# Next group's first layers before the second iteration's control blocks, its routing masks inside the first of them, and two sets of masked rows

### Which function is being tuned?

```python
x = x + layernorm(attention(layernorm(x)))
x = x + layernorm(ffn(layernorm(x)))

def ffn(xf):                                   # D = 1024, E = 8 experts, K = 2, H = 64
    logits = gelu(xf @ router_w1 + router_b1) @ router_w2 + router_b2
    topk_p, topk_i = top_k(softmax(logits), 2); topk_p /= topk_p.sum()
    v, integrated = 0, xf
    for _ in range(2):                         # ITERS
        ctx = concat([integrated, v])
        shared_ctrl = gelu(ctx @ shared_w1 + shared_b1) @ shared_w2 + shared_b2
        x_sh, v_sh = inl(shared_ctrl, integrated, v, mu)
        ctrl = [gelu(ctx @ w1[e] + b1[e]) @ w2[e] + b2[e]   for e in topk_i]
        x_r, v_r = sum over the two experts of topk_p * inl(ctrl, integrated, v, mu)
        x_next, v_next = sw * (x_sh, v_sh) + (1 - sw) * (x_r, v_r)
        halt = sigmoid(gelu(integrated @ halt_w1 + halt_b1) @ halt_w2 + halt_b2)
        integrated += halt * (x_next - integrated); v += halt * (v_next - v)
    return xf + integration_weight * (gelu(integrated @ refine_w1 + refine_b1) @ refine_w2 + refine_b2)

def inl(ctrl, x, v, mu):
    a, b, g = split(ctrl, 3)
    v_next = sigmoid(a) * v - softplus(b) * (x - mu)
    return x + 0.1 * sigmoid(g) * v_next, v_next
```

### What was edited?

On TensorE the A tiles of group g+1 stand behind the C tiles of group g, the router's turn before them, its four mask matmuls among the rounds of block 0 of `part_d` instead of block 1, and the halt logits of g+1 between the blocks. The last flips of a group come after block 0 of the next `part_b`. HL, HG, HS and the expert weights cw1 and cw2 exist twice, and the one-hot rows are copied into HL and HG for each iteration. The order of ScalarE, VectorE and SyncE follows; the ring has 10 slots instead of 12. In the core of the diff below, the changes of numbering and of indices are left out.

```diff
-RING = 12
+RING = 10
...
-    HS = nxt("HS", 256, BF16)
+    HS = [nxt("HS%d" % i, 256, BF16) for i in range(2)]
-    HL = nxt("HL", 1024, BF16)
-    HG = nxt("HG", 1024, BF16)
+    HL = [nxt("HL%d" % i, 1024, BF16) for i in range(2)]
+    HG = [nxt("HG%d" % i, 1024, BF16) for i in range(2)]
...
         def part_b(g, b):
-            if b == 0:
-                t.wait_ge(sem["v_hm"], 10 * g + 6)
-                t.wait_ge(sem["a_g"], tile_no[g, "A", 2] + 1)
             for k in range(6):
-                control(rnd(g, 0, b, k), k % 3, b, 1 + k // 3)
-
-                if g >= 2 and 6 * b + k < 9:
+                if b == 0 and k == 0:
+                    t.wait_ge(sem["a_g"], tile_no[g, "A", 2] + 1)
+                if b == 0 and k == 1:
+                    t.wait_ge(sem["v_hm"], 12 * g + 6)
+                control(rnd(g, 0, b, k), 0, k % 3, b, 1 + k // 3)
+
+                if g >= 2 and 6 * b + k < 8:
                     pieces_f(g - 2, 1, 2 * (6 * b + k), 2)
 
         def part_d(g, b):
-            if b == 0:
-                t.wait_ge(sem["v_hm"], 10 * g + 10)
-                t.wait_ge(sem["a_g"], tile_no[g, "C", 2] + 1)
             for k in range(9):
+                if b == 0 and k == 0:
+                    t.wait_ge(sem["a_g"], tile_no[g, "C", 2] + 1)
+                if b == 0 and k == 1:
+                    t.wait_ge(sem["v_hm"], 12 * g + 12)
                 if k < 3:
-                    control(rnd(g, 1, b, k), k, b, 1)
+                    control(rnd(g, 1, b, k), 1, k, b, 1)
                 else:
-                    control(rnd(g, 1, b, k), (k - 3) // 2, b, 2 if k % 2 == 1 else 0)
-                if g >= 1 and b == 0:
-                    pieces_f(g - 1, 0, 2 * k, 2)
-                if g + 1 < NG and b == 1 and 4 <= k < 8:
-                    route_mask(g + 1, k - 4)
+                    control(rnd(g, 1, b, k), 1, (k - 3) // 2, b, 2 if k % 2 == 1 else 0)
+                if g >= 1 and b == 0 and k >= 2:
+                    pieces_f(g - 1, 0, 2 * (k - 2), 2 if k < 8 else 4)
+                if g + 1 < NG and b == 0 and 1 <= k < 5:
+                    route_mask(g + 1, k - 1)
 
...
         def open_f(g, b):
             t.wait_ge(sem["a_g"], tile_no[g, "E", 15] + 1)
-            if b == 0 and g + 1 < NG:
+            if b == 0 and g + 2 < NG:
+                t.wait_ge(sem["a_g"], tile_no[g + 2, "A", 6] + 1)
+            if b == 0 and g + 2 == NG:
...
         route_tiles(0)
+        part_a(0)
         route_logits(0)
         route_turn(0)
         for i in range(4):
             route_mask(0, i)
+        halt(0, 0)
         for g in range(NG):
-            part_a(g)
+            part_b(g, 0)
             if g >= 1:
                 flip_last(g - 1)
-            part_b(g, 0)
             part_b(g, 1)
+            t.wait_ge(sem["v_cb"], 6 * g + 2)
+            flip(g, "i0", IB[0])
+            flip(g, "v0", VB[0])
             if g >= 1:
                 part_e(g - 1)
-            for b in range(2):
-                t.wait_ge(sem["v_cb"], 6 * g + 2 * b + 2)
-                flip(g, "i%d" % b, IB[b])
-                flip(g, "v%d" % b, VB[b])
+            t.wait_ge(sem["v_cb"], 6 * g + 4)
+            flip(g, "i1", IB[1])
+            flip(g, "v1", VB[1])
             if g + 1 < NG:
                 route_tiles(g + 1)
             for name in ("i1", "v1"):
                 t.wait_ge(sem[left(g, name)[0]], left(g, name)[1])
-            first_layers(g, "C", [intTv[:, kc, :] for kc in range(8)] + [vTv[:, kc, :] for kc in range(8)])
+            rhs = [intTv[:, kc, :] for kc in range(8)] + [vTv[:, kc, :] for kc in range(8)]
+            first_layers(g, "C", rhs, 0, 2)
+            if g + 1 < NG:
+                route_logits(g + 1)
+            first_layers(g, "C", rhs, 2, 7)
             halt(g, 1)
             if g + 1 < NG:
-                route_logits(g + 1)
+                route_turn(g + 1)
+                part_a(g + 1)
             part_d(g, 0)
             if g + 1 < NG:
-                route_turn(g + 1)
+                halt(g + 1, 0)
             part_d(g, 1)
...
-            gelu(tile_no[g, kind, 2], 64, HS[0:64, :], sb1_pp[0:64, :])
+            gelu(tile_no[g, kind, 2], 64, HS["AC".index(kind)][0:64, :], sb1_pp[0:64, :])
+
+            if kind == "A" and g > 0:
+                a.wait_ge(sem["v_hm"], 12 * g)
+            if kind == "C":
+                a.wait_ge(sem["v_hm"], 12 * g + 6)
             for c in range(4):
                 gelu(tile_no[g, kind, 3 + c], 128, HXv[:, c, :], eb1_pp[:, c:c + 1])
...
                 evac(rnd(g, 1, b, k), (0, 1, 2, 3, sa0, 5, sa1, 3, 5)[k], AF.Softplus if k < 3 else AF.Sigmoid)
                 if b == 0 and k == 3:
                     halt(g, 1)
-                if g + 1 < NG and b == 1 and 4 <= k < 8:
-                    route_mask(g + 1, k - 4)
-            if g + 1 < NG and b == 0:
-                route_weight(g + 1)
+                if g + 1 < NG and b == 0 and 1 <= k < 5:
+                    route_mask(g + 1, k - 1)
+                if g + 1 < NG and b == 0 and k == 3:
+                    route_weight(g + 1)
+                if g + 1 < NG and b == 1 and k == 5:
+                    residual_in(g + 1, 0)
 
...
         route_gelu(0)
+        gelus(0, "A")
         route_weight(0)
         for i in range(4):
             route_mask(0, i)
+        residual_in(0, 0)
         for g in range(NG):
-            gelus(g, "A")
-            residual_in(g, 0)
+            part_b(g, 0)
             if g >= 1:
                 empty(g - 1, "j1", intTv[:, :, 128:256], xbank16(g - 1, "j1").rearrange("p (c n) -> p c n", c=8))
-            part_b(g, 0)
             part_b(g, 1)
+            empty(g, "v0", vTv[:, :, 0:128], xbank16(g, "v0").rearrange("p (c n) -> p c n", c=8))
             if g >= 1:
                 part_e(g - 1)
             if g >= 2:
                 finish(2 * (g - 2) + 1)
-            for b in range(2):
-                empty(g, "v%d" % b, vTv[:, :, b * 128:(b + 1) * 128],
-                      xbank16(g, "v%d" % b).rearrange("p (c n) -> p c n", c=8))
+            empty(g, "v1", vTv[:, :, 128:256], xbank16(g, "v1").rearrange("p (c n) -> p c n", c=8))
             if g + 1 < NG:
                 route_gelu(g + 1)
             gelus(g, "C")
+            if g + 1 < NG:
+                gelus(g + 1, "A")
             part_d(g, 0)
             part_d(g, 1)
...
         def masked(g, it):
+
+            if it == 0 and g > 0:
+                v.wait_ge(sem["t_c"], 30 * (g - 1) + 12)
+            if it == 1 and g > 0:
+                v.wait_ge(sem["t_c"], 30 * g)
+            L, G = HLv[it], HGv[it]
+            v.tensor_copy(L[64:72, 3, :], OHT[0:8, 0:256]).then_inc(sem["v_hm"], 1)
+            v.tensor_copy(G[0:8, 0, :], OHT[0:8, 256:512]).then_inc(sem["v_hm"], 1)
             v.wait_ge(sem["a_g"], tile_no[g, "AC"[it], 6] + 1)
             v.wait_ge(sem["a_x"], left(g, "m3")[1])
-            v.tensor_tensor(HLv[:, 0:3, :], HXv[:, 0:3, :], MKv[:, 0:3, 0, :], ALU.mult).then_inc(sem["v_hm"], 1)
-            v.tensor_tensor(HLv[0:64, 3, :], HXv[0:64, 3, :], MKv[0:64, 3, 0, :], ALU.mult) \
-                .then_inc(sem["v_hm"], 1)
-            v.tensor_tensor(HGv[:, 1:4, :], HXv[:, 1:4, :], MKv[:, 1:4, 1, :], ALU.mult).then_inc(sem["v_hm"], 1)
-            v.tensor_tensor(HGv[64:128, 0, :], HXv[64:128, 0, :], MKv[64:128, 0, 1, :], ALU.mult) \
+            v.tensor_tensor(L[:, 0:3, :], HXv[:, 0:3, :], MKv[:, 0:3, 0, :], ALU.mult).then_inc(sem["v_hm"], 1)
+            v.tensor_tensor(L[0:64, 3, :], HXv[0:64, 3, :], MKv[0:64, 3, 0, :], ALU.mult).then_inc(sem["v_hm"], 1)
+            v.tensor_tensor(G[:, 1:4, :], HXv[:, 1:4, :], MKv[:, 1:4, 1, :], ALU.mult).then_inc(sem["v_hm"], 1)
+            v.tensor_tensor(G[64:128, 0, :], HXv[64:128, 0, :], MKv[64:128, 0, 1, :], ALU.mult) \
                 .then_inc(sem["v_hm"], 1)
 
...
         def route_set(g):
             v.wait_ge(sem["a_w"], g + 1)
-            v.tensor_scalar(cw1, wlo, osw_ap, None, ALU.mult)
-            v.drain()
-            v.tensor_scalar(cw2, cw1, -1.0, osw_ap, ALU.mult, ALU.add)
-            if g > 0:
-                v.wait_ge(sem["t_c"], 30 * g)
-            v.tensor_copy(HLv[64:72, 3, :], OHT[0:8, 0:256]).then_inc(sem["v_hm"], 1)
-            v.tensor_copy(HGv[0:8, 0, :], OHT[0:8, 256:512]).then_inc(sem["v_hm"], 1)
+            v.tensor_scalar(cw1[g % 2], wlo, osw_ap, None, ALU.mult)
+            v.drain()
+            v.tensor_scalar(cw2[g % 2], cw1[g % 2], -1.0, osw_ap, ALU.mult, ALU.add)
 
...
         def first(g, b):
...
             v.scalar_tensor_tensor(V1[b], T[8], nh[:, b:b + 1], T[7], ALU.mult, ALU.mult).then_inc(sem["v_k"], 1)
+            if g > 0:
+
+                v.wait_ge(sem["t_x"], pass_no[g - 1, "j%d" % b] + 1)
             v.drain()
             v.tensor_copy(IB[b], XI[b]).then_inc(sem["v_cb"], 1)
             v.tensor_copy(VB[b], V1[b]).then_inc(sem["v_cb"], 1)
...
         route(0)
         route_turn(0)
+        route_set(0)
```

(97 more changed lines are left out.)

### What does the profiler show before the change?

How to read it: one execution, slowest core, us unless ns; L and a number is a source line. 1 busy time by engine, 2 the same in 40 slices (tenths; PEclk the granted TensorE clock), 3 DMA queues, 4 the chain that set the end, 5 groups by cost and what they waited for, 6 DMA issues and landing times. The chain is left out here.

```text
span 2614.9 us, 36563 instructions; the slowest of 8 cores (2607.8 to 2614.9 us)
## 1 busy us (share of the span) xinstructions
PE 2216.5 (85%) x11344; PEld 1036.1 (40%) x11344; DVE 1040.6 (40%) x1427; ACT 1649.4 (63%) x1938; POOL 255.2 (10%) x316
## 2 busy tenths in 40 slices
PE   5999990999999999999998946797888888888875
PEld 3434440333333333333333423353544445454533
DVE  5433651000000000000010735867575758576761
ACT  1343321999999999999999344655454545454541
POOL 1200003200000000000000310001010111111112
PEclk9999995999999999999999978898988888888897
DMA  9943418923322222111110750043444435252546
GB/s 177 160 108 98 130 65 137 105 56 65 70 55 58 53 54 33 30 29 29 30 29 13 230 181 1 25 130 114 138 131 127 131 119 155 96 169 82 169 135 195
DMA packets 239896, 255.69 MB, mean 98 GB/s; under 512 B 145425, under 2 KB 159761, under 8 KB 237666
## 3 DMA queue, kind: packets, MB, share of 16 engines
q1 hardware_dynamic: 191522, 216.15, 30.7%
q0 software_dynamic: 48192, 37.21, 9.0%
HBM read 227.14 MB, written 50.59 MB: 106 GB/s over the span
## 5 line engine op out<-in xcount | busy, mean ns | idle before, releaser
L705 ACT ACTIVATE Ab<-pf 128x1024 bf16<-128x1024 f32 x1024 | 943.5, 1207 | 61.3 <-PE pf L678 60.3
L678 PE MATMUL pf<-Ab,Vb 128*65 128x512 bf16 x2048 | 611.4, 379 | 70.9 <-ACT Ab L705 36.9
L664 PE MATMUL pf<-QTa,KTa 65*128 65x512 bf16 x2048 | 610.3, 379 | 28.5 <-DMA QTa<-C 27.6
L1179 ACT ACTIVATE T<-pf 128x1024 f32<-128x1024 f32 x240 | 242.7, 1023 | 198.1 <-PE pf L1027 99.8
L678 PEld LDWEIGHTS pf<-Ab,Vb 128*65 128x65 bf16 x2048 | 223.3, 110 | 312.2 <-issue 94.2
L722 DVE COPY Osb<-pf 65x1024 f32<-65x1024 f32 x32 | 39.1, 1221 | 677.3 <-PE pf L678 677.3
L664 PEld LDWEIGHTS pf<-QTa,KTa 65*128 65x128 bf16 x2048 | 146.8, 96 | 353.2 <-issue 314.1
L393 PE MATMUL pf<-XnT,wT 128*128 128x512 bf16 x768 | 182.1, 383 | 2.0 <-DVE wT L443 1.1
L1026 PE MATMUL pf<-CW,HL 128*128 128x512 bf16 x480 | 159.1, 448 | 19.0 <-ACT T L1179 19.0
L525 ACT ACTIVATE sqt<-Kst 128x512 bf16<-128x512 bf16 x64 | 40.4, 631 | 171.8 <-DVE Kst L468 171.5
L1090 PE MATMUL pf<-ring,hrT 128*128 128x512 bf16 x512 | 143.5, 409 | 2.0 <-DMA ring<-s_fw 1.5
(11 more groups left out here) (223 smaller groups left out, 2571.2 us busy)
## 6 DMA issues: line engine op xcount, KB each, us to landing
ring<-s_fw SPq DMA_DIRECT2D x384, 256.0 KB, 3.8
xt<-xb SPq DMA_DIRECT2D x32, 512.0 KB, 10.5
s_v<-Vst SPq DMA_DIRECT2D x8, 1040.0 KB, 6.4
Vb<-s_v SPq DMA_DIRECT2D x16, 520.0 KB, 9.9
s_kt<-Kst SPq DMA_DIRECT2D x8, 1024.0 KB, 4.2
KTa<-s_kt SPq DMA_DIRECT2D x16, 512.0 KB, 6.2
rb<-s_rc SPq DMA_DIRECT2D x32, 256.0 KB, 3.8
f2f<-fw SPq DMA_DIRECT2D x16, 512.0 KB, 7.2
```

What stands on the lines that cost most here:

```text
L664: mm = t.matmul(bank(2 * (m % 3) + hf), KTa[bi][0:65, kt * 128:(kt + 1) * 128], QTa[bi][0:65, q0:q0 + 512], start=True, stop=True)
L678: mm = t.matmul(bank(6 + hf)[0:65, :], Vbv[:, kt, :], Abuf[m % 3][:, hf * 512:(hf + 1) * 512], start=kt == 0, stop=kt == 31)
L705: a.activation(out=Abuf[m % 3], in_=bank(2 * (m % 3), 2), func=AF.Exp, scale=0.125) \
L1179: a.activation(out=TS[slot], in_=bank(2 * (r % 2), 2), func=func).then_inc(sem["a_c"], 1)
```

### How fast was the old version?

| what | value |
|---|---|
| median of three runs | 2615.08 us |
| the profiled execution, its own time | 2616.43 us |
| its span in the trace | 2614.9 us |
| PE, DVE, ACT, POOL busy over the span | 85%, 40%, 63%, 10% |
| feed-forward, 2080.77 to 2206.42 us: one group | 125.65 us |
| same, PE, DVE and ACT busy (2079.70 to 2205.30) | 103.7, 86.5, 66.1 us |
| granted TensorE clock there | 0.89 |

### What did the forecast say?

In the feed-forward stage a ring of waits, mostly VectorE's long chain, was taken to bound each group; 11.5 + 2 - 3 = 10.5 us for 7 joins gave 2542 us, 2546 with the shorter ring, 8 in 10 between 2518 and 2588.

### What happened to the run time?

The kernel now needs 2.7% less time.

The kernel after the change takes 2546.5 us (median); beside it the kernel before took 2615.8 us. The ratio is 0.9734, with a 95% interval of 0.9712 to 0.9756: 69 us less. (In the diff above the line `load_residual(g + 1, b)` at the end of SyncE's loop is printed twice; the kernel has it once.)

A forecast was written before the change was run, and what follows sets the result against it.

The forecast's parts named there:

- The join saves 11.5 us: Between two groups, VectorE's 30.2 us to the end of the next `first(g,0)` shrinks by 11.5 us through overlap with `second(g,1)`.
- 2 us per group from TensorE's stall for the router's one-hot rows (OHT): In `second(g,1)`, VectorE's wait of about 2 us behind TensorE's OHT stall goes.
- The A tiles (the next group's first layers) cost 7.3 us and give over half back, 3 us net: Between C tiles and first rounds of D, seven A tiles add 7.3 us; over half returns, net cost 3 us.
- The sum, 10.5 us for each of 7 joins, 73 us: Over all joins: 11.5 + 2 - 3 = 10.5 us each, 73 us for seven, giving 2542 us.
- 4 us for the shorter ring: Whole kernel: the ring cut from 12 slots to 10 was charged 4 us, taking 2542 us to 2546.
- The strongest way to the other side: At joins: refine pieces run dry, ScalarE waits for the residual, A tiles give nothing back; near 2625 us, chance of slower 0.05.

### Why was the prediction right?

The prediction was 2546 us, with 2518 to 2588 as its range, and 2546.5 us was measured. The main cause of the 69 us is this: at the join of two groups of tokens the next group's first control rounds now run while VectorE is still in the last block of the group before, so that VectorE finds its next inputs evacuated. With only these rounds put back behind that block, all other parts of the change in place, the kernel took 0.9988 of the time before, and the change 0.9734. That mechanism was the prediction's, and it holds. That the number fits to 1 us is in part luck: its sum had two errors of 3 to 4 us per join, and they cancel.

In what follows `first` and `second` are VectorE's combining of the first and second iteration, for group g and block 0 or 1; times are of the slowest core's trace, a mean is over the seven periods from one group to the next.

- **The join saves 11.5 us** (30.2 us from the end of `second(g,1)` to the end of the next `first(g,0)`, less 16.1 us for the same operations without waits, less 2.6 us of masked rows that only move). Right in kind, too large: the mean fell from 28.6 to 17.6 us, 11.0 us, of which 2.6 us are the masked rows and 0.65 us a copy of the flipped state, both only moved to other stretches; 7.7 us are saved. The group that was read had the longest join of the seven, 1.6 us over the mean; the copy was left out; and the join is 1.5 us over the 16.1. In the group read it is 1.9 us over, of which 1.75 us are one wait for an evacuation that ScalarE makes late, because it sits 9.4 us on the load of a residual: with that load's use moved to the next block, the join took 16.2 us in each of the seven periods.
- **2 us per group from TensorE's stall for the router's one-hot rows (OHT).** Right: `second(g,1)` with what stands before it takes 26.6 us instead of 26.4 though the 2.6 us of masked rows moved into it, so some 2.5 us were saved. With masks and router's turn moved alone, the kernel before became 13.6 us faster, 2 us per group. TensorE's 35.4 us of waits for it were not the measure.
- **The A tiles (the next group's first layers) cost 7.3 us and give over half back, 3 us net.** Right in kind, too dear by 3.4 us: the stretch in which they now stand (flips, C tiles, A tiles, first rounds) has a mean of 31.0 us instead of 31.4 (over all eight cores 31.1 and 30.9). Where they stand it takes 31.7 us, 0.5 more than before; in the last period, which has none, 26.2 instead of 32.5. What gives their time back is what the prediction named, no pause and matmuls that start warm: on this core the granted clock over the whole stretch is 1.00 with the A tiles in it, and was 0.79 to 0.89 before. With the masks moved alone the stretch, without A tiles, took 27.5 us at a clock of 1.00 and 32.5 us at 0.84; an estimate from these rows is that the A tiles cost 4 us at the full clock, and the clock gives about as much back.
- **The sum, 10.5 us for each of 7 joins, 73 us.** Measured 10.4 us, 73.1 in all: 7.7 where 11.5 was expected, 2.5 for 2, and 0.4 gained where 3 were to be lost. The single periods gained 6.1 us (the first), 9.5 to 10.5 (the next five) and 16.4 (the last); the prediction had one figure for all, and the mean came out by that.
- **4 us for the shorter ring** (the slots for the refine weights, 10 instead of 12). Not shown: the kernel before with ten slots took 1.0006 of its time (0.9994 to 1.0017), not to be told from none. What stands in its place in the traces is a stretch behind the last period that is 3.6 us longer (91.0 to 94.6), and its cause is open; the first period starts 2.8 us earlier.
- **The strongest way to the other side**, a ring that runs dry at the last round of block 0 and ScalarE held by the residual, some 5 us of each such wait paid, 2625 us. Both waits came, 7.4 us on TensorE and 9.4 us on ScalarE at a join, and the price did not: all but 1.75 us lie beside VectorE's chain. With six ring pieces loaded earlier (ratio 0.9727), with the residual scaled later (0.9722), and with both (0.9722), the time stayed within the interval of the change itself.

What the prediction did not see is why nothing more comes from these waits. The one that does reach VectorE, 1.75 us, is removed by scaling the residual later; the dry ring then makes the refine layers' E tiles late and VectorE loses 1.64 us to them. With both removed TensorE is early, idles 2.85 us before the next flip of the state instead of 1.48, and runs what follows at a mean granted clock of 0.72 instead of 1.00, some 1.7 us. The price of the clock is shown: with the overlap undone, the same stretch, with the same 240 matmuls, takes 31.66 us in a period where the clock was 1.00, and 33.31 us in the next four, where it was 0.95 over the stretch. That the longer idle time is what lowers it is not: no run kept TensorE busy in that gap.

### What carries over to other kernels?

Find the engine whose chain closes the loop from one tile group to the next, and price a change by what that chain gets: removing 35 us of TensorE's waits gave 14, while letting the next group's rounds overlap VectorE's last block is worth 66 us in the kernel that has all other parts of the change. At such a join take the longest chain's time with waits, less the same operations' time where they run without any; but take it over all groups and not from one: here the group read gave 11.5 us, the mean of seven 9.9, and 7.7 came. Count waits removed elsewhere as nothing until the chain shows them. And where that chain waits for TensorE, write down TensorE's granted clock beside the length of the stretch: here it moved the stretch by up to 5 us with the same work in it.

### What did the runs show of the hardware?

TensorE's clock can take back an improvement of its inputs, and it is not steady from one group to the next. In the kernel with the masks moved alone the same 188 matmuls with what they wait for took 27.53 us at a granted clock of 1.00 in one group and 32.51 us at 0.84 in another. In the kernel after, with an idle time of 1.48 us ahead of the flip, sixteen R matmuls (the router's first layer) took 1.91 us; after 2.85 us, in the kernel with both waits removed, 3.09 us, with the granted clock at 0.72 over 6 us, a mix of the 2.4 and 1.2 GHz levels. Over five groups the mean of these matmuls is 272 ns in the kernel after, where that idle time was 1.0 to 1.8 us, and 388 ns with both waits removed, where it was 2.85 to 3.53 us. But the idle time at that place alone doesn't decide: with the overlap undone the clock over the 6 us was 1.00 in one group and 0.72 in another, both after 2.58 us idle; in the kernel before it was 1.00 in two groups and 0.83 or 0.84 in three, all after 1.98 us.

The Trainium skill, "TensorE: Matmul & The Clock Gate", section "HAM oscillation — how this bites in real kernels", says that a wait for data can put the clock back to its slow level, so that the work behind it starts cold. By that rule, this trace agrees in part: 0.72 came behind the longer waits, beside 1.00, but waits of the same length were followed by either.
